# Order of the indirect gathers on GpSimd in a four-layer graph kernel: row gathers in a piece, then the next block's adjacency pieces

## What was changed

The helper that issued a block's gathers slot by slot, piece and row in turn, is split in two. GpSimd now issues the four row gathers of a block, copies the next block's indices, issues the next block's four adjacency pieces, and then the gathers of best rows as before. The waits of each gather stay. The first pieces of block 2 move ahead of the loop, and the last two blocks stand behind it.

```diff
-            def gather_unit(v, h):
+            def gather_pieces(v, h):
                 first = isinstance(v, int) and v == 0
                 wait_apart(pool, picked, v + 1)
                 for b in range(UNIT):
                     if not first:
                         wait_apart(pool, listed_ready, v * UNIT + (b + 1 - UNIT))
                     pool.indirect_dma_start(
                         out=listed_f[0:SLOT, b, :], out_offset=None, in_=adjT,
                         in_offset=bass.IndirectOffsetOnAxis(ap=picks[h][:, b, 0:1], axis=0),
                     ).then_inc(listed_loaded[b], 16)
+
+            def gather_rows(v, h):
+
+                first = isinstance(v, int) and v == 0
+                for b in range(UNIT):
                     if not first:
                         if b < UNIT - 1:
                             wait_apart(pool, slot_used[b], v)
...
             pick(0, 0)
-            gather_unit(0, 0)
+            gather_pieces(0, 0)
+            gather_rows(0, 0)
             pool.wait_ge(lists_ready, 2)
             pick(1, 1)
-            gather_unit(1, 1)
+            gather_pieces(1, 1)
+            gather_rows(1, 1)
             pick(2, 0)
-            with pool.Fori(1, units * (KB // 2)) as pair:
+            gather_pieces(2, 0)
+            with pool.Fori(1, units * (KB // 2) - 1) as pair:
                 for h in range(2):
                     v = pair * 2 + h
-                    gather_unit(v, h)
+                    gather_rows(v, h)
                     pick(v + 1, 1 - h)
+                    gather_pieces(v + 1, 1 - h)
                     gather_best(v - 2)
+            gather_rows(more * KB + (KB - 2), 0)
+            pick(more * KB + (KB - 1), 1)
+            gather_pieces(more * KB + (KB - 1), 1)
+            gather_best(more * KB + (KB - 4))
+            gather_rows(more * KB + (KB - 1), 1)
+            gather_best(more * KB + (KB - 3))
             gather_best(more * KB + (KB - 2))
             gather_best(more * KB + (KB - 1), last=True)
```

## The program it belongs to

```python
def _L0_gnn_ref(x, A, theta, W, b, k):        # k = 4
    S = _laplacian(A)                         # A * dinv[:, None] * dinv[None, :]
    S = _poly(S, theta)                       # I + t0*S + t1*S@S, t = sigmoid(theta)
    S = _laplacian(S)
    rank = jnp.argsort(jnp.argsort(-S, axis=-1), axis=-1)
    S = S * jnp.where(rank < k, 1.0, 0.0)
    x = S @ x
    return x @ W.T + b

x = _layernorm(x + _L0_gnn_ref(x, adj, theta, W, b, 4))
x = _layernorm(x + _L1_gnn_ref(t, x, adj))    # 1 - 0.1*x - 0.01*sum(x*(adj@x))
x = _layernorm(x + _L2_gnn_ref(x, adj, W2, b2))
x = _layernorm(x + _L3_gnn_ref(x, adj, W3))   # (adj@x) @ W3
```

## Baseline

| what | value |
| --- | --- |
| runs | 561.72, 558.66, 560.53 us |
| profiled execution, its own time | 565.04 us |
| its span | 563.3 us |
| busy in the span: TensorE, VectorE, GpSimd, ScalarE | 415.2, 390.8, 199.7, 183.8 us |
| GpSimd, busy in 395 to 410 us | 11.48 of 15 us |
| TensorE, busy in 395 to 410 us | 14.55 of 15 us, granted clock 1.00 |
| DMA share in 395 to 410 us | 0.85, 313 GB/s |
| median from issue to landing, adjacency piece (`listed_f`) | 3.1 us |

### One profiled run, no edit

One profiled execution on the slowest core, in us unless ns is written; L12 is line 12 of the kernel. 1 busy time (PEld: TensorE's weight loads), 2 busy tenths in 40 slices (PEclk: granted clock), 3 DMA queues, 4 the chain that ended last, 5 costly groups with the idle time before them and its releaser, 6 DMA issues.

```text
span 563.3 us, 14300 instructions
## 1 busy us (share of the span) xinstructions
PE 415.2 (74%) x5420; PEld 282.1 (50%) x5420; DVE 390.8 (69%) x847; ACT 183.8 (33%) x320; POOL 199.7 (35%) x224
## 2 busy tenths in 40 slices
PE   2854455545577549999989998899999763696883
PEld 2754354445577514444444444445444333595883
DVE  3765788778779790677757677677777585647755
ACT  5668788889165570001011101010011100110112
POOL 1010000000200704577777777677777722000000
PEclk9999999999999999999999999999999995599797
DMA  8775888885400605988898888788888700000001
GB/s 221 223 250 215 280 269 244 267 266 219 150 3 3 236 24 190 338 321 312 299 362 327 313 312 334 278 315 318 308 310 343 266 9 12 1 3 3 2 3 39
DMA packets 27567, 115.35 MB, mean 205 GB/s; under 512 B 12240, under 2 KB 12368, under 8 KB 14544
## 3 DMA queue, kind: packets, MB, share of 16 engines
q0 software_dynamic: 13312, 61.75, 29.2%
q1 hardware_dynamic: 14208, 52.89, 29.0%
HBM read 108.46 MB, written 17.83 MB: 224 GB/s over the span
## 4 chain that ended last, share of the span: by engine, by line
DVE 29%; DMA 19%; issue 18%; PE 13%; POOL 10%; ACT 7%; SPq 1%; DVEq 1%; POOLq 1%; ACTq 0%
DMA slots<-adj 8%; DMA listed_f<-adjT,picks 6%; POOL gathered L443 4%; DMA gathered<-xw,gather_idx 4%; PE bank L1059 3%; POOL listed_f L420 3%; POOL slots L429 3%; PE bank L1061 3%; PE bank L1060 3%; DVE row L660 2%; DVE row L781 2%; DVE next_best L868 2%; DVE slots L656 2%; ACT row L536 2%; DVE row L859 2%
## 5 line engine op out<-in xcount | busy, mean ns | idle before, releaser
L1072 PE MATMUL bank<-ident,slots 128*128 128x128 f16 x512 | 60.4, 312 | 65.6 <-ACT slots L479 49.3
L1059 PE MATMUL bank<-slots,listed 128*128 128x512 f16 x256 | 97.0, 379 | 0.0
L1060 PE MATMUL bank<-slots,listed 128*128 128x512 f16 x256 | 97.0, 379 | 0.0
L1061 PE MATMUL bank<-slots,listed 128*128 128x512 f16 x256 | 97.0, 379 | 0.0
L1072 PEld LDWEIGHTS bank<-ident,slots 128*128 128x128 f16 x512 | 52.0, 146 | 70.6 <-ACT slots L479 43.3
L1059 PE MATMUL bank<-slots,at 128*128 128x64 f16 (+1 forms) x576 | 75.9, 220 | 12.9 <-DVE row L859 7.5
L429 POOL DMA_INDIRECT slots<-r_pairs,picks x64 | 65.0, 1016 | 31.0 <-issue 19.7
L1060 PE MATMUL bank<-slots,at 128*128 128x64 f16 (+1 forms) x576 | 75.7, 220 | 0.0
L1061 PE MATMUL bank<-slots,at 128*128 128x64 f16 (+1 forms) x576 | 75.6, 220 | 0.0
L420 POOL DMA_INDIRECT listed_f<-adjT,picks x64 | 62.4, 976 | 20.4 <-issue 14.6
L1059 PEld LDWEIGHTS bank<-slots,at 128*128 128x128 f16 x576 | 53.8, 101 | 25.6 <-DVE row L859 17.0
(11 more groups left out here) (184 smaller groups left out, 854.4 us busy)
## 6 DMA issues: line engine op xcount, KB each, us to landing
slots<-adj SPq DMA_DIRECT2D x16, 1024.0 KB, 6.8
slots<-r_pairs SPq DMA_DIRECT2D x16, 1024.0 KB
r_pairs<-slots SPq DMA_DIRECT2D x8, 1024.0 KB, 8.7
r_pairs<-row SPq DMA_DIRECT2D x8, 1024.0 KB, 8.7
listed_f<-adjT,picks POOLq DMA_INDIRECT x64, 3.1
slots<-r_pairs,picks POOLq DMA_INDIRECT x64
gathered<-xw,gather_idx POOLq DMA_INDIRECT x60
g_bc<-xT SPq DMA_DIRECT2D x1, 512.0 KB, 10.6
```

Of the source, the lines that this page charges most:

```text
L1059: nc.tensor.matmul(acc, lhs_hi, rhs_hi, start=start, stop=False, skip_group_check=skip)
L1060: nc.tensor.matmul(acc, lhs_hi, rhs_lo, start=False, stop=False, skip_group_check=skip)
L1061: return nc.tensor.matmul(acc, lhs_lo, rhs_hi, start=False, stop=stop, skip_group_check=skip)
L1072: ins = nc.tensor.transpose(banks[t][:, :].bitcast(F16)[:, bass.ts(k, P)], nat[u][:, part, bass.ts(h * KB // 2 + k, P)], ident16[:, :])
```

## Forecast, written ahead of the run

The prediction took GpSimd's issues and a two-block loop to bound the stage at 16.1 to 16.2 us a block. 560.5 + 8.5 for about 12 blocks - 4 gained gave 565 us, between 556.5 and 574.

## On the chip

Change in run time: +4.7%.

The kernel with the change takes 586.79 us (median of four, 585.75 to 588.79) against 561.12 us before: a ratio of 1.047, 95% interval 1.042 to 1.051, so 25.7 us slower. The profiled execution took 586.46 us (565.04 before), its span is 584.7 us (563.3). The profiled execution before lies above its four runs (558.66 to 562.50 us), so the traces can account for 21.4 us of the loss.

The account below looks back on a forecast made before the run.

Parts of the forecast that it names:

- GpSimd paced the stage: In the stage the change touches, GpSimd's twelve indirect DMA issues and one copy set 15.44 us a block.
- the pace could only rise: The change issues the same twelve gathers per block, so GpSimd's 15.44 us cannot fall; 16.1 to 16.2 us taken.
- a loop over two blocks: Best rows through VectorE, aggregation, products, last row gather, copy, pieces, back to best rows: 32.7 us for two blocks.
- The wait behind the copy of the indices: On GpSimd, adjacency pieces wait for their indices' copy: 0.54 us idle against 0.16, about 0.4 us more per block.
- The gain at the ends: Pieces no longer land behind megabytes of rows before VectorE needs their splits; 3 to 4 us back in the last block.

## Afterwards

### Why the prediction missed the size of the loss

The prediction was 565 us, from 556.5 to 574, slower at 0.53. The kernel got slower, but by 25.7 us, not 4.5.

**The main cause.** The gathers of best rows are now issued behind the next block's four adjacency pieces, and these wait for VectorE, which itself waits for best rows. With the best rows put ahead of the pieces again, and the row gathers left in a piece, the kernel took 565.99 us instead of 586.79 us: 20.8 us of the 25.7 us. In the trace the delay is a loop inside one block: 2.42 us until VectorE can begin on the best rows, 7.66 us on VectorE (finish the row, split, scale the tile, split), 1.06 us until the third piece goes, 6.24 us until the next last best row goes. Its sum, 17.38 us, is the block time; before, GpSimd's twelve issues set 15.44 us. The order with the best rows first also takes away a shorter wait, that of the first piece for the copy of its indices. With half of the pieces ahead of the best rows that wait stayed, GpSimd's waits for VectorE went in ten of twelve blocks, and these took 16.1 to 16.3 us (574.59 us in all). So the copy accounts for a block of some 16.1 us, and the loop for the way from there to 17.1 us.

**That GpSimd paced the stage, and that the pace could only rise: right.** None of the changed kernel's thirteen blocks takes less than 16.18 us; before, they took 15.54 us on average.

**The step that failed: taking a loop over two blocks, 16.4 us each, as the longest one, and so 16.1 to 16.2 us a block.** This put 0.7 us more on each of 12 blocks, 8.5 us in all; the trace has 26.0 us more over thirteen. The prediction saw that best rows behind the pieces close a loop, and followed it through TensorE and the last row gather. It did not follow the pieces' own wait: a piece of the next block needs the split of this block's piece, which VectorE makes for slots 2 and 3 only after scaling the tile, behind the finished row. Before, a piece asked for a split one block older, and that loop spanned two blocks. With these splits moved ahead of the scaling, a block took 16.3 to 16.9 us instead of some 17.3 us and the kernel 580.63 us. The predicted loop exists as well: with a second set of piece buffers the pieces' wait was gone, and the kernel still took 582.11 us, with TensorE waiting for the finished row, the row gathers for TensorE, and a lower clock in seven of thirteen blocks. Aggregating one block later did not help (589.53 us alone, 583.93 us with the second buffers), as TensorE's wait only moved to the scaling of the tile, which VectorE makes behind the same row.

The Trainium skill says that the queues of ScalarE, VectorE and GpSimd are strict FIFO ("PSUM — Partial Sum Buffer", Engine vs sequencer instructions). The trace agrees: the indices of the best rows were written by 344.34 us, and their first gather was issued at 351.54 us, behind four pieces.

**A term left out: TensorE's clock.** Before, it was at 2.4 GHz from 230 to 455 us; after, it fell to half speed in four of thirteen blocks. In sum: nine blocks of 17.1 us and four of 18.1 to 19.0 us make 228.0 us against 202.0 us. Of the 26.0 us, 13 x (17.12 - 15.54) = 20.5 us are the slower pace and 5.5 us lie in the four blocks with the lower clock; that the clock alone costs them was not tried. With the second buffers and the later aggregation together, five of twelve blocks had such a fall and took 12.8 us more than GpSimd's pace of 16.3 us, TensorE's idle time and its lower clock together.

**The wait behind the copy of the indices: right in kind, too small.** It was put at 0.4 us more a block (0.54 against 0.16 us). Where nothing else is waited for, it is 0.92 us, so 0.76 us more. The 0.54 us came from the first block, ahead of the loop in GpSimd's program; the trace before has one such wait inside that loop, of 0.95 us:

```profile
229.03 1.02 POOL L420 DMA_INDIRECT listed_f<-adjT,picks  x1 [0.95 <-POOL picks L411]
```

The Trainium skill says that an instruction's completion on GpSimd does not hold back the next one, and asks for a wait on the producer's semaphore where the next reads what another of GpSimd's cores wrote ("GPSIMD Engine Reference", Instruction dispatch). The 0.92 us are such a wait in these traces; the gather of best rows that followed the copy before had none on it.

**The gain at the ends: about right in size.** It was put at 3 to 4 us, in the last block. There 1.8 us came: from the issue of the last block's last row gather to the reciprocal in the finish of its row it took 31.04 instead of 32.81 us, and TensorE's wait of 2.76 us for the eviction is gone. The rest came at the start: the copy for block 3 came 3.0 us earlier (238.86 instead of 241.87 us), 1.7 us of which the first copy was early already. 26.0 - 3.0 - 1.8 = 21.2 us, the difference of the profiled executions being 21.4 us.

What stays open: why the kernel with the best rows moved back is still 0.8% slower than before (one of its blocks took 18.47 us with a lower clock), what the lower clock costs by itself, and which idle spells make it fall.

### What to carry to other kernels

When work is moved ahead in an engine's program order, ask what now stands behind it, and follow every wait of the moved instruction round to itself; count how many blocks the round spans, since losing one block of distance can turn slack into the pace. Cutting one wait of such a round mostly shows the next one: putting the late transfer first was worth 20.8 us, while four edits of the waits around it gained between nothing and 6 us. TensorE, where it idles between blocks, may pay again with its clock.

### What the runs showed of the hardware

In the changed kernel's loop a GpSimd gather that waits for the copy of its own indices on the same engine started 0.92 us after the copy, and ahead of the loop, where the wait asks for a fixed count, 0.54 and 0.27 us after it. A gather that did not wait for the copy started 0.16 us after it. Why the waits differ was not tried.

In the changed kernel TensorE's clock fell from 2.4 to 1.2 GHz with an idle spell of 5.11 us (250 to 255 us). Shorter spells were followed by a lower clock in some blocks (2.76 us, then 0.62 from 362 to 366 us) and not in others (2.85 us, then 1.00 from 346 to 350 us).
